# A two-block FFN and linear-attention kernel: idle products on TensorE in the waits of the first and last steps

## The chip, the cores and the metric

The kernel runs on one core of a Trainium2 chip. The metric is the device time of one execution in microseconds; the time before is the median of three runs. Engines are named as the profile names them: PE (TensorE products), PEld (its weight loads), DVE (VectorE), ACT (ScalarE), POOL (GpSimd), SP (SyncE, which here only issues DMAs).

## The reference

The input x is 8 x 1024 x 256 in f32. Three residual blocks follow one another, each behind a layer norm:

```
x = x + 0.5 * ffn(layernorm(x))
x = x + attention(layernorm(x))
x = x + 0.5 * ffn(layernorm(x))

ffn(x):       xr, xk = mu * x + (1 - mu) * x_prev        # x_prev: the row before
              out = sigmoid(xr Wr^T) * (square(relu(xk Wk^T)) Wv^T)
attention(x): q = x Wq + bq; k, v = (x Wk + bk) Wc We, (x Wv + bv) Wc We
              heads of 16, 16 query heads over 4 key heads, feature elu + 1
              causal linear attention (running sums of k v and of k), out / den
              o Wo + bo, plus x, then layer norm with gamma and beta
```

## The kernel before

**Tiles and steps.** A step works on 128 rows of two sequences at once (`p` = 0, 1), 256 channels each. There are STEPS = 32 steps: four pairs of sequences, eight row tiles each. The whole chain of a step is cut into stages, and each engine has a list of stages with a lag (`body`, for PE lines 488 to 505): at iteration i an engine does stage s for step i - lag(s). The helper `run` (line 208) writes iterations 0 to 5 out, loops over 6 to 31, and writes the last ones out again. In the written-out iterations the step number k is a Python integer, in the loop it is not, so what tests `isinstance(k, int)` is placed in the first and last iterations alone.

**Order.** Each engine works through its own queue in the order of its `body`; semaphores (`wait_ge`, `then_inc`) tie the queues together. `upto(k)` is the count that says that step k is done. A wait in PE's queue stops everything behind it there.

**PE's stages.** `ffn_T1` and `ffn_T2` (lines 353, 359) transpose the normalised rows of the first and second FFN into bank_T, `attn_T` (399) those of the attention; `ffn_K`, `ffn_R`, `ffn_V` (364 to 397) are the three FFN products, each eight of 128x256; `kv_product`, `q_product`, `k_transpose`, `state_growth`, `scores` and `attend` (405 to 475) are the attention, `output_transpose` and `output_product` its end. In the f32 products the weights are loaded for each product. Helpers `transposes` (345) and `products` (334) record lines 348 and 337. `bank_free` (340) waits until a bank's former content has been read.

**The start.** SP loads x of step 0, the FFN weights, x of step 1, then the other weights (lines 248 to 253). POOL makes the identity (860, 861), then the masks. PE waits for the identity (`consts`) and the FFN weights (`ffn_loaded`), transposes twelve blocks (300 to 305), DVE scales them to wkT, wrT, wvT (637 to 640). With the first steps PE also does the set-up of the attention weights (lines 307 to 332), and DVE `attention_weights` (643 to 658), which waits for all loads and, at line 657, for the product of line 319; the statistics of x of step 1 stand behind that in DVE's queue.

**Around attend.** Before `attend` of a step, SP copies v into a block-diagonal form: `mask_v` (three DMAs, line 271) and `place_v` (sixteen DMAs, line 278). `attend` waits for them (`v_placed`), for the masked scores (`A["A"]`, DVE) and for the states (`A["st"]`, POOL). It writes both halves of bank_B.

**Per step of the second FFN**, ACT normalises x2 (`normalise_x2`, line 534, factors from POOL), PE transposes (`ffn_T2`), ACT makes the part of the previous row (line 537), DVE mixes (line 700), PE multiplies (`ffn_K` and on). In the last two iterations nothing else is left beside this chain.

Of the kernel before, what the change touches and what calls it, by code (L numbers as in the profile page):

```python
# [9 lines left out]
P = 128  # L10
# [4 lines left out]
def macaron_program(nc, x, Wq, bq, Wk, bk, Wv, bv, Wc, We, Wo, bo, gamma, beta, W_r, W_k, W_v, mu_r, mu_k, out):  # L15
# [15 lines left out]
    B, S, D = x.shape  # L31
# [15 lines left out]
    with ctx:  # L47
        def sb(name, *shape):
            return ctx.enter_context(nc.sbuf_tensor(name, list(shape), F32))

        def sem(name):
            return ctx.enter_context(nc.semaphore(name))
# [6 lines left out]
        wkT, wrT, wvT = (sb(f"{n}T", P, CI, D) for n in ("wk", "wr", "wv"))  # L59
# [13 lines left out]
        ident = sb("ident", P, P)  # L73
# [13 lines left out]
        def ffn_buffers(n):  # L87
            f = Ffn()
            f.stats, f.mv = sb(f"{n}_stats", P, 2, 6), sb(f"{n}_mv", P, 2, 2)
            f.veps, f.rstd = sb(f"{n}_veps", P, 2), sb(f"{n}_rstd", P, 2)  # L90
            f.negm, f.nmr = sb(f"{n}_negm", P, 2), sb(f"{n}_nmr", P, 2)
            f.h = sb(f"{n}_h", P, 2, D)
            f.w = sb(f"{n}_w", P, 2, CI, 2, P + 1)
            f.carry = sb(f"{n}_carry", P, NT + 1, 2 * CI * 2)
            f.xk, f.xr = sb(f"{n}_xk", P, 2, CI, 2, P), sb(f"{n}_xr", P, 2, CI, 2, P)
            f.relu, f.ka = sb(f"{n}_relu", P, CI, 2, P), sb(f"{n}_ka", P, 2, CI, 2, P)
            f.mixed = {"xk": f.xk, "xr": f.xr}
            f.th, f.t1 = sb(f"{n}_th", P, 2, D), sb(f"{n}_t1", P, 2, D)
            f.s = {s: sem(f"{n}_{s}_done") for s in
                   ("stats", "mv", "veps", "rstd", "nmr", "h", "hTp", "w", "carry", "xk", "xr",  # L100
                    "kp", "relu", "ka", "rp", "th", "vp",
                    "t1", "y")}
            return f

        f1, f2 = ffn_buffers("f1"), ffn_buffers("f2")
# [14 lines left out]
        kbd = sb("kbd", P, NC, J, C)  # L120
        yq, eq = sb("yq", P, G, P), sb("eq", P, G, P)
# [14 lines left out]
        def psum(name, banks=1):  # L136
            return ctx.enter_context(nc.psum_tensor(name, [P, banks * 512], F32))

        bank_T, bank_K, bank_R, bank_V = (psum(n) for n in ("bank_T", "bank_K", "bank_R", "bank_V"))
        bank_A, bank_B = psum("bank_A", 2), psum("bank_B", 2)  # L140
        bank_A0, bank_A1, bank_B0, bank_B1 = (b[:, n * 512:(n + 1) * 512] for b in (bank_A, bank_B) for n in range(2))

        def by_half(bank):
# [4 lines left out]
        psK = bank_K[:, :].rearrange("q (c n) -> q c n", c=CI)  # L148
# [14 lines left out]
        wT_done, w_ready = sem("wT_done"), sem("w_ready")  # L163
        setup_pe, setup_dve = sem("setup_pe"), sem("setup_dve")
        A = {n: sem(f"a_{n}_done") for n in (
            "stats", "mv", "veps", "rstd", "nmr", "h", "hTp", "hT", "h2b", "x1b", "kvp", "qp", "yk", "vaug",
            "ek", "kf", "kTp", "kbd", "yq", "eq", "qf", "Sp", "sp", "st0", "st", "stc", "Ap", "A", "Op",
            "den", "rden", "o", "oTp", "oT", "wp", "y", "ystats", "ymv", "yveps", "yrstd", "z", "x2")}
# [35 lines left out]
        LAST = STEPS - 1  # L204
# [27 lines left out]
        def has(k):  # L232

            return not isinstance(k, int) or 0 <= k <= LAST

        def upto(k):

            return min(k, LAST) + 1 if isinstance(k, int) else k + 1
# [55 lines left out]
        def _(pe):  # L294
            mm, tr = nc.tensor.matmul, nc.tensor.transpose


            pe.wait_ge(consts, 1)
            pe.wait_ge(ffn_loaded, FFN_ALL)
            for raw, bank in ((wk_raw, bank_K), (wr_raw, bank_R), (wv_raw, bank_V)):  # L300
                for ci in range(CI):
# [5 lines left out]
            def attention_weight_transposes():  # L307

                pe.wait_ge(kv_loaded, KV_ALL)
                for n, raw in enumerate((kraw, vraw)):  # L310
                    for ci in range(CI):
                        last = tr(bank_B0[0:KV, (n * CI + ci) * P:(n * CI + ci + 1) * P], raw[:, ci, :], ident[:])
                last.then_inc(setup_pe, 1)
                tr(bank_B1[0:KV, 0:KV], wc_sb[:], ident[0:KV, 0:KV]).then_inc(setup_pe, 1)
# [19 lines left out]
            def products(out_of, lhs_of, rhs_of):  # L334

                for ci in range(CI):
                    last = mm(out_of, lhs_of(ci), rhs_of(ci), start=ci == 0, stop=ci == CI - 1)  # L337
                return last

            def bank_free(evacuated, k):  # L340

                if has(k):
                    pe.wait_ge(evacuated, upto(k))

            def transposes(ps, src, done):
                for p in range(2):
                    for ci in range(CI):
                        last = tr(ps[:, ci, p, :], src[:, p, ci * P:(ci + 1) * P], ident[:])  # L348
                last.then_inc(done, 1)
# [1 line left out]


            def ffn_T1(k, q):
                pe.wait_ge(f1.s["h"], upto(k))
                bank_free(f2.s["xk"], k - 4)
                bank_free(f2.s["xr"], k - 4)
                transposes(psT1, f1.h, f1.s["hTp"])

            def ffn_T2(k, q):
# [4 lines left out]
            def ffn_K(k, q, f, other, other_k):  # L364

                if f is f1 and isinstance(k, int) and k == 0:
                    attention_weight_transposes()
                pe.wait_ge(f.s["xk"], upto(k))
                bank_free(other.s["relu"], k + other_k)
                if f is f1 and isinstance(k, int) and k == 0:  # L370
                    pe.wait_ge(w_ready, 1)
                for co in range(CI):
                    last = products(psK[:, co, :], lambda ci: wkT[:, ci, co * P:(co + 1) * P],
                                    lambda ci: f.xk[:, q, ci].rearrange("q p t -> q (p t)"))
                last.then_inc(f.s["kp"], 1)
# [21 lines left out]
                last.then_inc(f.s["vp"], 1)  # L397

            def attn_T(k, q):
                pe.wait_ge(A["h"], upto(k))  # L400
                bank_free(f1.s["xk"], k + 1)
                bank_free(f1.s["xr"], k + 1)
                transposes(psTA, h2, A["hTp"])
# [50 lines left out]

            def attend(k, q):

                pe.wait_ge(A["A"], upto(k))
                pe.wait_ge(v_placed[q], 16 * NC * J * (k // 2 + 1))
                pe.wait_ge(A["st"], upto(k))
                bank_free(A["yq"], k)  # L460
                bank_free(A["kbd"], k)
                for p in range(2):
                    for g in range(G):
                        for n in range(NC):
                            mm(psO[n * C:(n + 1) * C, p, g * J:(g + 1) * J].rearrange("q j d -> q (j d)"),  # L465
                               am[:, p, n, g, :], vbd[:, q, p, n].rearrange("q j d -> q (j d)"),
                               start=g == 0, stop=False, skip_group_check=True, tile_position=(0, n * C))
                for g in range(G):
                    for n in range(NC):
                        for p in range(2):  # L470
                            last = mm(psO[n * C:(n + 1) * C, p, g * J:(g + 1) * J].rearrange("q j d -> q (j d)"),
                                      qf[p * KV:(p + 1) * KV, q, g, n * C:(n + 1) * C],
                                      st[p * KV:(p + 1) * KV, q, n, :], start=False, stop=g == G - 1,
                                      skip_group_check=True, tile_position=(p * KV, n * C))
                last.then_inc(A["Op"], 1)
# [12 lines left out]
            def body(stage):  # L488
                stage(ffn_V, 5, f2, f1, 3)
                stage(output_product, 3)  # L490
                stage(ffn_T2, 4)
                stage(q_product, 2)
                stage(ffn_R, 1, f1, f2, -4)
                stage(state_growth, 2)
                stage(ffn_V, 1, f1, f2, -4)
                stage(k_transpose, 2)
                stage(ffn_K, 4, f2, f1, 3)
                stage(ffn_T1, 0)
                stage(scores, 2)
                stage(ffn_R, 4, f2, f1, 3)  # L500
                stage(attend, 2)
                stage(attn_T, 1)
                stage(ffn_K, 0, f1, f2, -4)
                stage(output_transpose, 2)
                stage(kv_product, 1)
# [489 lines left out]
```

## Time and profile before

| | before |
|---|---|
| median of 3 runs | 740.22 us (738.75 to 742.8) |
| the profiled execution, its own time | 742.99 us |
| its span | 741.2 us |
| mean granted TensorE clock | 0.979 |
| PE / PEld busy | 697.4 us (94%) / 577.0 us (78%) |
| DVE / ACT / POOL busy | 497.7 / 426.5 / 362.1 us |
| DMA packets | 76172, 24.50 MB |

The span runs from the first to the last instruction. A row "128x256 f32 x8" of PE in the timeline is eight products in a row, with the time from the first start to the last end; since products are pipelined, the next group may start before that end. What stands in brackets is the time in which the engine was idle before the row, and who ended it. The granted clock is the share of full speed that the throttle granted in a stretch.

### The profile page before, as it was taken

The numbers are of one execution on the slowest core, as the hardware profiler recorded it, in microseconds if no ns is written. First come the engines' busy times: TensorE is split into PE (matmuls) and PEld (weight loads), VectorE is DVE, ScalarE is ACT, GpSimd is POOL, SyncE is SP. The second block draws the span as 40 slices with busy tenths as digits, with TensorE's granted clock in tenths as the row PEclk, the third lists the DMA queues.
The fourth block names the chain that finished last, engine by engine and source line by source line (L and its number), as shares of the span: only waits on it lengthen the run. The fifth ranks groups of instructions, "written<-read, shape, count | busy, mean of one in ns | idle before, by whom it ended". The sixth has DMA issues, their size and how long they took to land. (4 is left out here: it accounts for less than half of the span.)

```text
span 741.2 us, 23468 instructions
## 1 busy us (share of the span) xinstructions
PE 697.4 (94%) x8383; PEld 577.0 (78%) x8383; DVE 497.7 (67%) x1455; ACT 426.5 (58%) x1025; POOL 362.1 (49%) x705
## 2 busy tenths in 40 slices
PE   4667999999999999999999999999999999999865
PEld 3556878888888888888888888888888888888754
DVE  3246677667776776677767766777677767776651
ACT  2344566665666666656666666666666666665522
POOL 4243445455554554555545545555545455554431
PEclk9889899999999999999999999999999999999988
DMA  5011011111111111111111111111011111110110
GB/s 144 1 26 24 11 25 25 39 34 37 38 24 23 37 37 37 32 37 38 23 23 37 37 37 32 37 38 27 20 37 37 37 34 35 38 23 10 25 45 28
DMA packets 76172, 24.50 MB, mean 33 GB/s; under 512 B 58096, under 2 KB 76144, under 8 KB 76144
## 3 DMA queue, kind: packets, MB, share of 16 engines
q1 hardware_dynamic: 75280, 23.97, 13.4%
q8 instruction: 17, 0.28, 0.2%
q10 hardware_dynamic: 864, 0.16, 0.1%
q14 instruction: 11, 0.09, 0.0%
HBM read 10.26 MB, written 8.39 MB: 25 GB/s over the span
## 5 line engine op out<-in xcount | busy, mean ns | idle before, releaser
L337 PE MATMUL bank_K<-f_xk,wkT 128*128 128x256 f32 x512 | 128.3, 396 | 7.5 <-DVE f_xk L706 7.5
L902 POOL TENSOR_TENSOR f_negm<-f_mv,neg_one 128x2 f32<-128x2 f32 x64 | 12.6, 197 | 248.7 <-DVE f_mv L677 248.7
L337 PE MATMUL bank_R<-wrT,f_xr 128*128 128x256 f32 x512 | 130.4, 398 | 0.0
L337 PE MATMUL bank_V<-wvT,f_ka 128*128 128x256 f32 x512 | 124.4, 386 | 0.0
L337 PEld LDWEIGHTS bank_K<-f_xk,wkT 128*128 128x128 f32 x512 | 96.6, 199 | 21.8 <-DVE f_xk L706 8.2
L337 PEld LDWEIGHTS bank_R<-wrT,f_xr 128*128 128x128 f32 x512 | 94.8, 194 | 20.3 <-issue 5.3
L337 PEld LDWEIGHTS bank_V<-wvT,f_ka 128*128 128x128 f32 x512 | 92.3, 190 | 22.8 <-issue 12.8
L718 DVE SCALAR_TENSOR_TENSOR f_t<-f_th,bank_V 128x512 f32<-128x512 f32 x64 | 44.0, 687 | 78.0 <-issue 75.9
L548 ACT ACTIVATE f_w<-f_carry 128x8 f32 (+1 forms) x64 | 13.9, 218 | 101.6 <-PE bank_T L348 101.6
L423 PE MATMUL bank_B<-h2T,wkvq 128*64 128x128 f32 x1024 | 63.0, 276 | 0.0
L337 PE MATMUL bank_A<-wo_p,attnT 128*128 128x256 f32 x256 | 60.6, 379 | 0.0
L423 PEld LDWEIGHTS bank_B<-h2T,wkvq 128*64 128x64 f32 x1024 | 55.2, 137 | 5.4 <-issue 5.3
L706 DVE SCALAR_TENSOR_TENSOR f_xk<-bank_T,muk,f_w 128x256 f32<-128x256 f32 x128 | 55.3, 472 | 4.8 <-ACT f_w L551 4.8
L594 ACT ACTIVATE kbd<-bank_B,kmask 128x128 f32<-128x128 f32 x128 | 36.6, 369 | 35.3 <-PE bank_B L430 35.3
L924 POOL TENSOR_TENSOR x<-x_in,f_t 128x512 f32<-128x512 f32 x32 | 40.7, 1272 | 33.0 <-DVE f_t L718 33.0
L706 DVE SCALAR_TENSOR_TENSOR f_xr<-bank_T,mur,f_w 128x256 f32<-128x256 f32 x128 | 55.6, 476 | 0.0
L551 ACT ACTIVATE f_w<-bank_T,omur 128x256 f32<-128x256 f32 x128 | 53.8, 480 | 0.0
L337 PEld LDWEIGHTS bank_A<-wo_p,attnT 128*128 128x128 f32 x256 | 48.5, 190 | 6.5
L551 ACT ACTIVATE f_w<-bank_T,omuk 128x256 f32<-128x256 f32 x128 | 52.7, 463 | 0.0
L465 PEld LDWEIGHTS bank_B<-vbd,am 128*32 128x32 f32 x2048 | 33.3, 114 | 21.6 <-issue 21.2
L465 PE MATMUL bank_B<-vbd,am 128*32 128x68 f32 x2048 | 38.7, 230 | 11.2 <-issue 11.2
L954 POOL TENSOR_TENSOR st<-sp,st 128x204 f32<-128x204 f32 x32 | 31.7, 991 | 35.7 <-DVE sp L761 35.7
(119 smaller groups left out, 1352.3 us busy)
## 6 DMA issues: line engine op xcount, KB each, us to landing
x_in<-in_L_attn_x_dram SPq DMA_DIRECT2D x32, 256.0 KB, 2.8
vbd<-vaug SPq DMA_DIRECT2D x512, 4.0 KB, 1.8
out_dram<-x SPq DMA_DIRECT2D x32, 256.0 KB, 2.1
vaug<-vaug SPq DMA_DIRECT2D x32, 51.0 KB, 2.1
vaug<-vaug SPq DMA_DIRECT2D x32, 34.0 KB, 2.0
vaug<-vaug SPq DMA_DIRECT2D x32, 17.0 KB, 1.9
wk_raw<-in_L_ffn_W_k_dram SPq DMA_DIRECT2D x1, 256.0 KB, 3.9
wr_raw<-in_L_ffn_W_r_dram SPq DMA_DIRECT2D x1, 256.0 KB, 4.4
```

Of the source, the lines that this page charges most:

```text
L337: last = mm(out_of, lhs_of(ci), rhs_of(ci), start=ci == 0, stop=ci == CI - 1)
L423: last = mm(psQ[p * KV:(p + 1) * KV, g, :], wkvq[:, ci, (2 + g) * KV:(3 + g) * KV], h2T[:, ci, p, :], start=ci == 0, stop=ci == CI - 1, sk ...
L465: mm(psO[n * C:(n + 1) * C, p, g * J:(g + 1) * J].rearrange("q j d -> q (j d)"), am[:, p, n, g, :], vbd[:, q, p, n].rearrange("q j d -> q ...
L548: activation(columns[:, :, 0], f.carry[:, n], ACT.Copy)
L551: last = activation(f.w[:, i, ci, :, 1:], ps[:, ci], ACT.Identity, scale=omu[:, ci:ci + 1])
L594: last = activation(kbd[:, :, j, :], psKT.rearrange("q (c s) -> q c s", c=NC), ACT.Identity, scale=kmask[:, j:j + 1])
L706: last = v.scalar_tensor_tensor(out=f.mixed[name][:, q, ci], in0=ps[:, ci], scalar=mu[:, ci:ci + 1], in1=f.w[:, i, ci, :, 0:P], op0=ALU.mu ...
L718: v.scalar_tensor_tensor(out=f.t1[:], in0=f.th[:], scalar=1.0, in1=psV, op0=ALU.add, op1=ALU.mult).then_inc(f.s["t1"], 1)
L902: g_.tensor_tensor(negm[:], mv[:, :, 0], neg_one[:], ALU.mult)
L924: g_.tensor_tensor(x1[:, q], x_in[:, k % NT], f1.t1[:], ALU.add).then_inc(f1.s["y"], 1)
L954: g_.tensor_tensor(st[:, q, 1:], sp[:, 0:NC - 1], st[:, q, 0].unsqueeze(1).broadcast_to([P, NC - 1, VW]), ALU.add).then_inc(A["st"], 1)
```

## The change

It adds products of weights with themselves to PE's queue: 34 of 128x128 on the identity into bank_K, behind the wait for the identity and ahead of the wait for the weights; and products of 128x256 of a block of wkT with wkT in `ffn_T1` of step 1 (8, into bank_T), in `ffn_K` of the first FFN of step 0 (9, into bank_K), in `ffn_K` of the second FFN of steps 30 and 31 (13 each), in `attn_T` of step 0 (14, into bank_A1) and in `attend` of steps 0 and 1 (18 each, into bank_B0). Each stands ahead of the wait for the stage's own data, and where a bank has to be free or wkT has to be there, that wait is put in front of them. What they write is overwritten by the stage that follows.

```diff
--- before.py
+++ after.py
@@ -295,7 +295,18 @@
             mm, tr = nc.tensor.matmul, nc.tensor.transpose
 
 
+            def idle_products(out, weights, moving, n):
+
+                for _ in range(n):
+                    mm(out, weights, moving, start=True, stop=True, skip_group_check=True)
+
+            def fill_products(k, steps, out, n):
+
+                if isinstance(k, int) and k in steps:
+                    idle_products(out, wkT[:, 0, 0:P], wkT[:, 0, :], n)
+
             pe.wait_ge(consts, 1)
+            idle_products(bank_K[:, 0:P], ident[:], ident[:], 34)
             pe.wait_ge(ffn_loaded, FFN_ALL)
             for raw, bank in ((wk_raw, bank_K), (wr_raw, bank_R), (wv_raw, bank_V)):
                 for ci in range(CI):
@@ -351,9 +362,10 @@
 
 
             def ffn_T1(k, q):
-                pe.wait_ge(f1.s["h"], upto(k))
                 bank_free(f2.s["xk"], k - 4)
                 bank_free(f2.s["xr"], k - 4)
+                fill_products(k, (1,), bank_T[:, 0:D], 8)
+                pe.wait_ge(f1.s["h"], upto(k))
                 transposes(psT1, f1.h, f1.s["hTp"])
 
             def ffn_T2(k, q):
@@ -365,10 +377,14 @@
 
                 if f is f1 and isinstance(k, int) and k == 0:
                     attention_weight_transposes()
+                bank_free(other.s["relu"], k + other_k)
+                if f is f1:
+                    if isinstance(k, int) and k == 0:
+                        pe.wait_ge(w_ready, 1)
+                    fill_products(k, (0,), psK[:, 0, :], 9)
+                else:
+                    fill_products(k, (LAST - 1, LAST), psK[:, 0, :], 13)
                 pe.wait_ge(f.s["xk"], upto(k))
-                bank_free(other.s["relu"], k + other_k)
-                if f is f1 and isinstance(k, int) and k == 0:
-                    pe.wait_ge(w_ready, 1)
                 for co in range(CI):
                     last = products(psK[:, co, :], lambda ci: wkT[:, ci, co * P:(co + 1) * P],
                                     lambda ci: f.xk[:, q, ci].rearrange("q p t -> q (p t)"))
@@ -397,6 +413,7 @@
                 last.then_inc(f.s["vp"], 1)
 
             def attn_T(k, q):
+                fill_products(k, (0,), bank_A1[:, 0:D], 14)
                 pe.wait_ge(A["h"], upto(k))
                 bank_free(f1.s["xk"], k + 1)
                 bank_free(f1.s["xr"], k + 1)
@@ -454,11 +471,12 @@
 
             def attend(k, q):
 
+                bank_free(A["yq"], k)
+                bank_free(A["kbd"], k)
+                fill_products(k, (0, 1), bank_B0[:, 0:D], 18)
                 pe.wait_ge(A["A"], upto(k))
                 pe.wait_ge(v_placed[q], 16 * NC * J * (k // 2 + 1))
                 pe.wait_ge(A["st"], upto(k))
-                bank_free(A["yq"], k)
-                bank_free(A["kbd"], k)
                 for p in range(2):
                     for g in range(G):
                         for n in range(NC):
```

## Rows read from the trace of the kernel before

**Rows 1.** The page: the span, and in 40 slices PE's busy tenths and granted TensorE clock.

```profile
span 741.2 us, 23468 instructions
...
PE   4667999999999999999999999999999999999865
...
PEclk9889899999999999999999999999999999999988
```

**Rows 2.** The waits of PE, longest first: total us, times, longest.

```profile
PE bank_B L465 <- issue: 11.2, 4, 4.9
```

**Rows 3.** Timeline of PE, start: start us, us, what [idle before <-releaser].

```profile
8.06 1.09 PE L303 MATMUL bank_K<-ident,wk_raw 128*128 128x128 f32 x4 [8.06 <-DMA mur<-in_L_ffn_mu_r_dram]
...
10.65 1.06 PE L348 MATMUL bank_T<-ident,f_h 128*128 128x128 f32 x4
...
12.49 0.31 PE L314 MATMUL bank_B<-ident,wc_sb 64*64 64x64 f32 x1
14.46 3.78 PE L337 MATMUL bank_K<-f_xk,wkT 128*128 128x256 f32 x8 [1.66 <-DVE f_xk L706]
18.04 3.04 PE L337 MATMUL bank_R<-wrT,f_xr 128*128 128x256 f32 x8
21.01 0.33 PE L319 MATMUL bank_A<-we_sb,wcT 64*64 64x64 f32 x2
...
25.34 0.66 PE L348 MATMUL bank_T<-ident,f_h 128*128 128x128 f32 x4 [2.09 <-ACT f_h L522]
29.54 1.08 PE L348 MATMUL bank_T<-ident,h 128*128 128x128 f32 x4 [3.54 <-DVE f_xr L706]
```

**Rows 4.** Timeline of PE, 40 to 100 us.

```profile
51.35 2.04 PE L465 MATMUL bank_B<-vbd,am 128*32 128x68 f32 x64 [4.90 <-issue]
...
72.90 2.04 PE L465 MATMUL bank_B<-vbd,am 128*32 128x68 f32 x64 [4.02 <-issue]
...
95.69 1.15 PE L465 MATMUL bank_B<-vbd,am 128*32 128x68 f32 x64 [0.87 <-issue]
...
97.57 0.66 PE L348 MATMUL bank_T<-ident,h 128*128 128x128 f32 x4
98.06 1.89 PE L337 MATMUL bank_K<-f_xk,wkT 128*128 128x256 f32 x8
99.79 0.60 PE L348 MATMUL bank_A<-ident,attn 128*128 128x128 f32 x4
```

**Rows 5.** Windows of PE: stretch, length, PE busy, granted clock, DMA share, GB/s.

```profile
29.54:33.97 4.43, 4.43 (x13) 0.50 0.00 0
51.35:54.47 3.12, 3.12 (x128) 0.50 0.25 87
72.90:79.82 6.92, 6.92 (x145) 0.60 0.15 40
95.69:100.23 4.54, 4.54 (x145) 1.00 0.17 60
717.86:724.19 6.33, 6.33 (x17) 0.55 0.13 44
729.34:734.59 5.25, 5.25 (x17) 0.67 0.12 42
```

**Rows 6.** Timeline of PE, the tail.

```profile
717.86 3.78 PE L337 MATMUL bank_K<-f_xk,wkT 128*128 128x256 f32 x8 [3.22 <-DVE f_xk L706]
...
729.34 2.85 PE L337 MATMUL bank_K<-f_xk,wkT 128*128 128x256 f32 x8 [2.67 <-DVE f_xk L706]
```

**Rows 7.** Timeline of the other engines, single rows.

```profile
1.26 0.29 POOL L861 TENSOR_SCALAR_AFFINE_SELECT ident<-ident 128x128 f32<-128x128 f32 x1 [0.24 <-POOL ident L860]
...
15.84 0.48 DVE L652 COPY wkvq<-wq_raw 128x256 f32<-128x256 f32 x2
...
721.86 0.20 POOL L905 TENSOR_TENSOR f_nmr<-f_negm,f_rstd 128x2 f32<-128x2 f32 x1
...
724.88 1.08 ACT L522 ACTIVATE f_h<-x,f_nmr,f_rstd 128x256 f32<-128x256 f32 x2
```

## The prediction

> **What bounds the kernel now.** I read the page first: [rows 1] give a span of 741.2 us and a granted TensorE clock that is full almost everywhere and dips only in slices 2 to 5 and at the end. That same stretch is where PE waits. The list of PE's waits says for what: the costliest is the attention product at line 465, 11.2 us in four waits [rows 2], so the queue of PE is what I then followed in order of time.
>
> Between about 100 and 690 us PE is busy without a break (its row in [rows 1]), so PE sets the pace there and a gain at the front is carried to the end, and one at the end counts fully. Everything that matters here is in the start, the tail and the clock in both.
>
> The start [rows 3]: the first transposes wait for the weights until 8.06, the K products of step 0 wait 1.66 us for DVE's mix, the first transposes of step 1 wait 2.09 us, the h2 transposes 3.54 us. After that the attention product waits 4.90, 4.02 and 0.87 us in steps 0 to 2 [rows 4]; the rows name no engine for it, and by the code that leaves SP's sixteen placing DMAs. Their chain starts at the kv product of the step, so it moves with it. In the tail the K products of the last two steps wait 3.22 and 2.67 us [rows 6].
>
> What follows each wait runs slowly. Eight products of 128x256 take 1.73 us from start to start at full clock (98.06 to 99.79, [rows 4]), which is 0.216 each; the first eight of the run take 3.58 us (14.46 to 18.04, [rows 3]), 0.447 each: the ratio of 2.4 and 1.2 GHz, near enough, though the row of the windows has no low clock to show before the record's first change. So PE is at the low level up to somewhere in the R products of step 0 (18.04 to 21.01, 2.97 us for eight). [rows 5] show the low level again: 0.50 in 29.54 to 33.97 and in 51.35 to 54.47, 0.60 in 72.90 to 79.82, 0.55 and 0.67 in the two tail stretches, and 1.00 in the same sequence one step later (95.69 to 100.23).
>
> **The change, part by part.** It adds 127 products to PE's queue (34 of 128x128 on the identity, then 8, 9, 14, 2x18 and 2x13 of 128x256) and no DMA, nothing on another queue. The waits that were moved ahead (the bank and weight waits of K, the yq and kbd waits of attend) were passed before by the work in front: attend follows scores, which needs kbd and qf. They cost nothing. The reader has to compare each fill with its gap. Four transposes show 0.66 us but the next group starts after 0.49 (97.57, 98.06, [rows 4]), so a gap is the idle time plus 0.17.
>
> Fills at the full clock: the 8 at step 1 take 1.73 us in a gap of 2.26; the 14 take 3.02 in 3.71; the 18 take 3.89 in 5.07 and in 4.19; the 13 take 2.81 in 3.39 and in 2.84. All fit, two of them with 0.3 us or less. The 9 ahead of the first K products take 1.94 in a gap of 1.83, but that gap grows, since the transposes ahead of it get shorter (below). So the fills cost 0 by themselves if the clock is high; for the two close ones I allow 0 to 0.5 us. The 34 on the identity can start at 1.55, when POOL has made it [rows 7]. At the spacing of cold transposes (2.59 us for twelve, 0.216) they would end at 8.9, 0.84 late against 8.06. The low stretches of [rows 5] lasted 3.1 us (all of 51.35 to 54.47), 4.4 us and some 5.7 us (0.55 over 6.33 us) of work before the clock rose. Raised after 3.1 to 5.7 us of products, the 34 end at 7.1 to 8.3. I take no delay, and keep 0 to 0.84.
>
> What a held clock gives back, each from rows at both levels:
> - The twelve weight transposes and the four of step 0: 2.59 us becomes three times 0.49, saving 1.12, and another 0.37 for the last four: 1.49.
> - K and R of step 0, 14.46 to 21.01: 6.55 us becomes about 3.5 (twice 1.73 and a little), saving 3.05. The line 319 product behind them lets DVE go on to the statistics of step 1, so all that follows moves.
> - h2 transposes and K of step 1: 4.43 becomes 0.49 + 1.73, saving 2.21.
> - attend of step 0: 3.12 becomes 1.88 (95.69 to 97.57), saving 1.24.
> - attend, transposes, K and output transposes of the next step: 6.92 becomes 4.54, saving 2.38.
> - Tail, K and R of step 30: 6.33 becomes 3.5. The next transposes then wait for ACT's h, which at 724.88 now follows the tanh behind R, and could start at 722.06, when POOL's factors are there [rows 7]; they end up 2.7 earlier, not 2.83.
> - Tail, K and R of step 31: 5.25 becomes 3.5, saving 1.75; ACT's two passes from K to ka still fit beside R.
>
> Start 10.37, tail 4.45, together 14.8 us. The profiled execution itself took 742.99 us, so the same execution would take 728.2. It stands 2.8 us above the median of 740.22. If the 2.8 belongs to the recording, the median goes to 725.4; if it is time lost at the low clock, the fills remove it and the median goes to 728.2. Nothing shows which; I take the middle, **727.0 us**.
>
> One step is weaker than the others. The PE work from 8.06 to 12.8 is transposes alone, 4.7 us of them, and still the K products behind ran at 0.447 us each [rows 3], while 3.12 us of small products were enough in [rows 5]. The Trainium skill, TensorE: Matmul & The Clock Gate, in its part on PE-mode transpose, says that transposes do not count as PE work towards the full clock in the same way. By that rule the clock won at 7 us is lost again in the transposes, which is the first rival below.
>
> **The rivals.**
> 1. *The transposes lose the clock again.* The nine fills then run at 0.447, 4.0 us from about 10.4, so K starts near 14.4 as now: the 1.49 is gone, and up to as much again of K's own time. Result 728.5 to 731, say 730. For it: the slow K after 4.7 us of transposes. Against: that stretch had started low, so it doesn't tell of holding.
> 2. *One or two fills do not hold.* The clock still falls in one of the gaps of attend or in the tail, or the fills of 18 and 13, that fit by 0.3 us and 0.03 us, come late. Losing both attend stretches gives back 1.24 + 2.38: 730.6; with one of the tail's 1.75 to 2.7 added, 733. For it: four gaps must all be held.
> 3. *The start is set by another chain.* DVE's copies of wq at 15.84 [rows 7] wait for all loads; the product of line 319 would come at 21.01 - 1.49 - 3.05 = 16.5, which is also when these copies can be done, so I see no loss, but it is close. If all of the start's 10.4 us went so, only the tail would be left: 737.4, no change that a measurement can tell.
> 4. *Slower: the fills run at the low level.* A product of weights with themselves, in which the result goes nowhere, might not keep the clock up. At 0.447 us the fills need 4.0, 6.3, 8.1 (twice) and 5.8 (twice) us against gaps of 1.83, 3.71, 5.07, 4.19, 3.39 and 2.84: late by 2.2, 2.6, 3.0, 3.9, 2.4 and 3.0, with 0.84 at the start 17.9 us. The clock is high as most gaps begin and falls within them, so about half: 740 + 9 = 749, at most 758. It decides if the granted clock falls within a gap before two thirds of the fill are through. Against it: these are ordinary products, and the same form at line 337 did raise the clock in each stretch of [rows 5].
>
> **How the numbers follow.** The forecast (725 to 729.5) 0.62, rival 1 0.13, rival 2 0.12, rival 3 0.07, rival 4 0.06. Half a per cent, 3.7 us, is about what a measurement of this kernel tells from no change; so faster by more than that means under 736.5, and holds in the first three cases: 0.87. Within it is rival 3, 0.07; slower is rival 4, 0.06. The range starts at 722.5 (the lowest run before, 738.75, less 14.8 is 724.0, and 1.5 for stretches that were colder than I priced them) and goes to 734.5 (rivals 1 and 2, and both ends of the fills' overruns); rivals 3 and 4 are left out.
>
> **What would show it.** Right: the granted clock full from about 7 us to the end; K of step 0 starting near 13.0 and its eight products in 1.8 us; the product of line 319 near 16.5; the h2 transposes near 25; attend of step 0 some 6.7 us earlier than its 51.35; attend of step 1 near 65 with its fill ending just ahead; the K to R stretches of the tail in 3.5 us each, and the same PE-bound middle in between. Rival 1 shows as fill products 0.447 apart around 11 us; rival 2 as a clock of 0.5 in one of the later stretches; rival 3 as DVE waiting for loads at 14 to 16 us and long PE gaps behind; rival 4 as fills that end after the data they cover. A middle (100 to 690 us) whose length changed would make the whole argument wrong.

## The result, and the profile after

The changed kernel takes 755.22 us in the median of four runs (754.25 to 756.91), against 740.41 before (one run more than the 740.22 of the table): a ratio of 1.020, interval 1.0165 to 1.0235. It is slower by about 2%, where 727 and a gain were forecast. The profiled execution itself took 756.91 us, its span 755.2, which is 14.0 over the span before.

The page after:

```profile
span 755.2 us, 23974 instructions
...
PE 734.6 (97%) x8637; PEld 610.2 (81%) x8637; DVE 497.6 (66%) x1455; ACT 426.3 (56%) x1025; POOL 361.2 (48%) x705
...
PE   9999989999999999999999999999999999999887
...
PEclk9999999999999999999999999999999999999999
```

The same count on the page before, and its row of the K products:

```profile
PE 697.4 (94%) x8383; PEld 577.0 (78%) x8383; DVE 497.7 (67%) x1455; ACT 426.5 (58%) x1025; POOL 362.1 (49%) x705
...
L337 PE MATMUL bank_K<-f_xk,wkT 128*128 128x256 f32 x512 | 128.3, 396 | 7.5 <-DVE f_xk L706 7.5
```

Read it against [rows 1]. The clock is full in every slice: that part of the forecast came true. The count says what did not. PE has 8637 rows, and the page before had 8383: 254 more, where the change writes 127 products. **Each f32 product of the code is two rows of the trace.** I had taken one row as one product. So where the text ahead of the result calls a row "128x256 f32 x8" eight products, it is four, and `ffn_K`, `ffn_R` and `ffn_V` are four products each.

The timeline of PE after, the start and the first two attentions (start us, us, what, idle before and releaser), which answers to [rows 3, 4]:

```profile
1.60 9.81 PE L301 MATMUL bank_K<-ident 128*128 128x128 f32 x68 [1.60 <-POOL ident L879]
11.25 0.60 PE L314 MATMUL bank_K<-ident,wk_raw 128*128 128x128 f32 x4
...
13.70 4.15 PE L301 MATMUL bank_K<-wkT 128*128 128x256 f32 x18
17.69 1.89 PE L348 MATMUL bank_K<-f_xk,wkT 128*128 128x256 f32 x8
19.41 1.89 PE L348 MATMUL bank_R<-wrT,f_xr 128*128 128x256 f32 x8
21.23 0.33 PE L330 MATMUL bank_A<-we_sb,wcT 64*64 64x64 f32 x2
...
23.32 3.62 PE L301 MATMUL bank_T<-wkT 128*128 128x256 f32 x16
26.77 0.60 PE L359 MATMUL bank_T<-ident,f_h 128*128 128x128 f32 x4
27.21 6.21 PE L301 MATMUL bank_A<-wkT 128*128 128x256 f32 x28
33.26 0.60 PE L359 MATMUL bank_T<-ident,h 128*128 128x128 f32 x4
...
47.89 8.04 PE L301 MATMUL bank_B<-wkT 128*128 128x256 f32 x36
55.86 1.16 PE L483 MATMUL bank_B<-vbd,am 128*32 128x68 f32 x64
...
72.08 8.04 PE L301 MATMUL bank_B<-wkT 128*128 128x256 f32 x36
80.05 1.15 PE L483 MATMUL bank_B<-vbd,am 128*32 128x68 f32 x64
```

Line 301 is the fill. The nine ahead of K take 3.99 us (13.70 to 17.69) for 18 rows, the eight 3.45, the fourteen 6.05, the eighteen 7.97: 0.43 to 0.44 us each, at the full clock. None of the real products behind them shows an idle time any more; they come late because the fill is in front of them in the same queue. The waits had gaps of 1.83, 2.26, 3.71, 5.07 and 4.19 us, so each fill from step 1 on is late by 1.2 to 3.8. Between the fills the forecast gains can be read off: K to the small product takes 3.54 us (17.69 to 21.23) and not 6.55, so what was 3.2 us late at K is 0.2 late there.

The tail after, which answers to [rows 6]:

```profile
728.08 5.78 PE L301 MATMUL bank_K<-wkT 128*128 128x256 f32 x26
733.69 1.89 PE L348 MATMUL bank_K<-f_xk,wkT 128*128 128x256 f32 x8
...
739.46 5.78 PE L301 MATMUL bank_K<-wkT 128*128 128x256 f32 x26
745.08 1.89 PE L348 MATMUL bank_K<-f_xk,wkT 128*128 128x256 f32 x8
```

The shift against before, stage by stage, from the same rows of both traces: +3.2 us at the first transposes, +0.2 at the small product of the set-up, +3.7 at the h2 transposes, +4.5 and +7.2 at the two attentions, and +13.6 at the attention of the last step (720.34 against 706.73). At the end it is +14.0: the tail's fills cost what its clock gives back. So some 5 us are left by the start (+4.8 where K and the kv product of step 2 are through, 84.59 against 79.82), 0.4 by the tail, and almost 9 are lost in the middle, where I had expected no difference. The middle has three causes in view. Its step takes 21.26 us instead of 21.145, which is 3.0 us in 26 steps. PE stops twice, for 3.6 us together, with nothing that the profile names. And `attend` waits longer for its placing DMAs in step 2 (1.69 us, 0.87 before) and in the last step (2.13, 1.41 before), 1.5 us together; no run takes this third cause apart. The list of PE's waits after (total us, times, longest):

```profile
PE bank_B L483 <- DMA vbd<-vaug: 3.8, 2, 2.1
...
PE bank_T L359 <- issue: 1.8, 1, 1.8
PE bank_B L489 <- issue: 1.8, 1, 1.8
```

The first row is attend's wait for the placing DMAs, the 11.2 us of [rows 2] cut to 3.8. The other two lie in the middle of a group (after the first of four transposes, and after 33 of 64 rows of state products), where the code has no wait.

### The profile page after: what moved, and what is told of

It is laid out like the page before. It is cut to its first block, busy times and chain, and to the rows that moved or that the text cites. A ratio compares the mean times of both kernels' runs of the same rounds, so it can differ in the third digit from the quotient of the medians.

```text
span 755.2 us, 23974 instructions
## 1 busy us (share of the span) xinstructions
PE 734.6 (97%) x8637; PEld 610.2 (81%) x8637; DVE 497.6 (66%) x1455; ACT 426.3 (56%) x1025; POOL 361.2 (48%) x705
## 4 chain that ended last, share of the span: by engine, by line
PE 94%; SPq 3%; issue 1%; DVE 1%; DMA 0%; ACT 0%; POOLq 0%; POOL 0%; ACTq 0%
PE bank_R L348 15%; PE bank_V L348 15%; PE bank_K L348 14%; PE bank_B L440 8%; PE bank_A L348 7%; PE bank_T L359 7%; PE bank_B L483 5%; PE bank_A L468 4%; PE bank_B L348 4%; PE bank_B L489 3%; PE bank_K L301 3%; SPq L278 3%; PE bank_B L456 2%; PE bank_B L301 2%; PE bank_A L359 2%
## 5 line engine op out<-in xcount | busy, mean ns | idle before, releaser
L348 PE MATMUL bank_R<-wrT,f_xr 128*128 128x256 f32 x512 | 127.3, 391 | 0.0
L348 PE MATMUL bank_K<-f_xk,wkT 128*128 128x256 f32 x512 | 121.1, 379 | 0.0
L348 PEld LDWEIGHTS bank_R<-wrT,f_xr 128*128 128x128 f32 x512 | 92.2, 189 | 19.0 <-issue 5.3
L348 PEld LDWEIGHTS bank_K<-f_xk,wkT 128*128 128x128 f32 x512 | 92.5, 190 | 12.3
L948 POOL TENSOR_TENSOR x<-x,f_t 128x512 f32<-128x512 f32 x32 | 40.5, 1266 | 14.4 <-DVE f_t L736 14.4
L583 ACT ACTIVATE f_relu<-bank_K 128x512 f32<-128x512 f32 x64 | 37.4, 585 | 17.1 <-PE bank_K L348 17.1
```

What stands on the lines that cost most here:

```text
L583: activation(f.relu[:].rearrange("q c p t -> q (c p t)"), bank_K[:, :], ACT.Relu).then_inc(f.s["relu"], 1)
L948: g_.tensor_tensor(x3[:, q], x2[:, q], f2.t1[:], ALU.add).then_inc(f2.s["y"], 1)
```

## The experiments

Twelve runs. The time before, measured beside them, was 738.7 to 739.5 us.

**Halved fills.** Of each fill half is left: if a product costs twice what I took, half of them is the change that I had priced.

```diff
-idle_products(bank_K[:, 0:P], ident[:], ident[:], 34)
+idle_products(bank_K[:, 0:P], ident[:], ident[:], 17)
 # T1 8 -> 4, K of step 0 9 -> 4, K of the tail 13 -> 6, attn_T 14 -> 7, attend 18 -> 9
```

> The change with every fill halved (17 on the identity, then 4, 4, 7, 9, 9, 6, 6). Theory P (price): a 128x256 product in f32 is two rows of the trace, so it costs 0.43 us and not 0.22, and the fills of the change overran their gaps by 3.2 to 4.8 us each; halved they fit, the clock still holds, and the gains forecast (10.4 us at the start, 4.4 in the tail) come through, less some 3 us for the new order of waits in the loop: 730 to 733 us. Rival C (code): the loss is the length of the new code and its loading, not the fills; then half of the products leaves about half of the loss, 746 to 750 us. Rival H (hold): half a gap of fill no longer holds the clock; then low stretches return and the time is near 740.

Measured: 733.53 us (731.66 to 734.32), ratio 0.991 (0.988 to 0.994). Theory P came out, though 0.5 us above its range of 730 to 733; C (746 to 750) and H (near 740) fell.

**Only the new order of the waits.** All counts set to 0.

> The change with no added product at all, only its new order of waits in ffn_T1, ffn_K and attend. In the loop the step of the changed kernel is 21.26 us against 21.145, with 0.09 of it between the K products and the transposes of ffn_T1. Theory W: the order of the waits costs that in each of 26 steps, 3.0 us: 743.4 us, and the loop's step is 21.26 again. Rival: the 0.11 us comes from elsewhere (data later, code); then 740.4 and a step of 21.145, which is also what my prediction said of the moved waits (they cost nothing).

Measured: 744.14 us, ratio 1.0067 (1.0043 to 1.009); the loop's step is 21.26 (attend starts at 117.10, 138.36, 159.63). The moved waits are not free: they cost 4.8 us here, of which the loop's steps are 3.0.

**Halved fills, old waits.** The same as the first, and

```diff
 def ffn_T1(k, q):
-    bank_free(f2.s["xk"], k - 4)
-    bank_free(f2.s["xr"], k - 4)
     fill_products(k, (1,), bank_T[:, 0:D], 4)
     pe.wait_ge(f1.s["h"], upto(k))
+    bank_free(f2.s["xk"], k - 4)
+    bank_free(f2.s["xr"], k - 4)
 # ffn_K and attend likewise; attend has a second wait for yq ahead of its fill in steps 0 and 1,
 # and ffn_K of step 0 keeps the weight wait ahead of its fill
```

> Halved fills and the old order of waits in all steps. Theory P with W: the forecast of the prediction comes true, 727 to 729 us, loop step 21.145. If the waits cost nothing: the same as e1_half. Rival C: 746 to 750; rival H: near 740.

Measured: 731.64 us (729.4 to 732.72), ratio 0.988 (0.984 to 0.992), 2.6 us above the upper end of what was expected; the same kernel run again (below) gave 728.99. The timeline of PE in it:

```profile
7.96 0.66 PE L314 MATMUL bank_K<-ident,wk_raw 128*128 128x128 f32 x4 [0.36 <-DMA mur<-in_L_ffn_mu_r_dram]
...
10.47 1.99 PE L301 MATMUL bank_K<-wkT 128*128 128x256 f32 x8
12.68 1.99 PE L348 MATMUL bank_K<-f_xk,wkT 128*128 128x256 f32 x8 [0.22 <-DVE f_xk L726]
...
16.33 0.32 PE L330 MATMUL bank_A<-we_sb,wcT 64*64 64x64 f32 x2
...
24.88 0.63 PE L359 MATMUL bank_T<-ident,h 128*128 128x128 f32 x4 [0.52 <-DVE f_xr L726]
...
61.90 4.15 PE L301 MATMUL bank_B<-wkT 128*128 128x256 f32 x18
65.99 1.15 PE L485 MATMUL bank_B<-vbd,am 128*32 128x68 f32 x64
...
86.93 0.65 PE L491 MATMUL bank_B<-st,qf 64*32 64x68 f32 x39
89.96 0.44 PE L491 MATMUL bank_B<-st,qf 64*32 64x68 f32 x25 [2.37 <-issue]
```

The real groups of the start wait for their data again, by 0.2 to 0.5 us: the fills fit. The attention of step 1 follows its fill at once, so that one only just fits. K at 12.68, the small product at 16.33, the h2 transposes at 24.88 are the places that the prediction named (13.0, 16.5, 25). The last row is a stop inside the attention of step 2; the kernel before has none.

**Full fills, old waits.**

> The full fills of the change, the old order of waits. Theory P with W: 755.2 less 3.0, so 751.5 to 753, with the fills' overruns unchanged. If the waits cost nothing: 755.

Measured: 750.79 us, ratio 1.016 (1.012 to 1.020), just under the range. With the old waits, halving the fills is worth 19.2 us (731.64 against 750.79).

**Where a stop inside a group comes from.** The third kernel with 13 products on the identity in place of 17.

> e3_half_old_waits with 13 instead of 17 products on the identity: 16 instructions of PE's queue fewer (8 product rows and 8 weight loads) ahead of everything. In e3 PE stops for 2.37 us in the attention of step 2, between the 39th and the 40th row of the state products (line 491), while a 16 KB instruction transfer is under way. Theory C1: that stop is PE's next block of instructions arriving late, so its place is fixed by the count of instructions: it moves 8 product rows later, behind the 47th. Rival: it is a wait for data or the bank (states, placing DMAs), so it stays where it is or moves with the time. Total within 1.5 us of e3's 731.6.

Measured: 731.35 us, a single execution. The stop in it:

```profile
86.31 0.72 PE L491 MATMUL bank_B<-st,qf 64*32 64x68 f32 x47
89.33 0.36 PE L491 MATMUL bank_B<-st,qf 64*32 64x68 f32 x17 [2.31 <-issue]
```

39 rows before, 47 now: it moved by the eight rows (four products) that were taken out 80 us earlier. So its place is fixed by the count of instructions. In the third kernel one transfer of the queue for instructions starts in 87 to 88 us, and the stop lasts until 89.96. Such a transfer starts within 3 us ahead of both stops of the change too (in 102 to 103 and in 145 to 147 us). In the kernel before, the change and the third kernel that queue moves nothing between 210 and 660 us, and in no run does a stop of over 0.25 us inside a group lie behind 161 us. The Trainium skill, Runtime: NRT & Kernel Launch, on instruction fetch, says that an engine's instructions come in blocks of 16 KB, 256 of them, and that this is mostly hidden. The size agrees: the page after counts 19 transfers and 0.31 MB on that queue. The hiding does not hold at these places: the attention is 256 instructions (128 product rows and their weight loads) in less than 2 us, and PE stopped 2.37 us in it. That the block is late because PE uses its instructions up so fast is a reading of this, not tested by itself.

**Which moved wait costs.** The kernel before with the two bank waits of `ffn_T1` ahead of that for h, nothing else.

> The kernel before with nothing but the waits of ffn_T1 in the new order (the two bank waits ahead of the wait for h). If that one order costs the 0.11 us per loop step: loop step 21.25 us, total 742 to 743. If it comes from ffn_K or attend: 21.145 and the time of before.

Measured: 742.46 us, ratio 1.0038 (1.0017 to 1.0058). One of its steps, the K products of the second FFN and the transposes behind them:

```profile
150.71 1.89 PE L337 MATMUL bank_K<-f_xk,wkT 128*128 128x256 f32 x8
152.58 0.65 PE L348 MATMUL bank_T<-ident,f_h 128*128 128x128 f32 x4
```

and the same place before:

```profile
132.62 1.89 PE L337 MATMUL bank_K<-f_xk,wkT 128*128 128x256 f32 x8
134.40 0.63 PE L348 MATMUL bank_T<-ident,f_h 128*128 128x128 f32 x4
```

1.87 us from start to start against 1.78. With that the step is 21.27 (134.91 to 156.18), so this one order gives the whole 0.11 us, in each of 26 looped steps 3.0 us. The traces show where the time goes. Of the three waits the one that ends last is that for DVE's xr of the second FFN, which has to be read out of bank_T; ACT's h was ready 2.7 us before. The last xr and the weight loads of the transposes, before and then with the new order:

```profile
133.38 0.87 DVE L706 SCALAR_TENSOR_TENSOR f_xr<-bank_T,mur,f_w 128x256 f32<-128x256 f32 x2
134.37 0.42 PEld L348 LDWEIGHTS bank_T<-ident,f_h 128*128 128x128 f32 x4 [0.26 <-issue]
...
151.47 0.87 DVE L706 SCALAR_TENSOR_TENSOR f_xr<-bank_T,mur,f_w 128x256 f32<-128x256 f32 x2
152.57 0.42 PEld L348 LDWEIGHTS bank_T<-ident,f_h 128*128 128x128 f32 x4 [0.38 <-issue]
```

From the end of xr to the first weight load it is 0.12 us before (134.25 to 134.37) and 0.23 with the new order (152.34 to 152.57): the 0.11 us. In the old order the wait for xr stands last, in the new one the wait for h comes behind it and still has to be worked through, though h is there. That fits, but no run takes it apart.

**Fewer instructions for the same filling.** The third kernel with fills of 128x512 over the whole bank, about half as many.

```diff
-idle_products(out, wkT[:, 0, 0:P], wkT[:, 0, :], n)
+idle_products(out, wkT[:, 0, 0:P], wkT[:].rearrange("q c d -> q (c d)"), n)
 # T1 2, K of step 0 2, K of the tail 3, attn_T 3, attend 4
```

> e3 with its fills made of 128x512 products (2, 2, 3, 3, 4 in place of 4, 4, 6, 7, 9; 17 on the identity as before): about the same time of PE in each gap from half of the instructions. Theory C1: up to the attention of step 2 there are 72 instructions fewer, so the block boundary leaves the attention (36 product rows later is in the K products behind it, where PE takes 0.22 us a row and not 0.013) and the stop of 2.4 us and the low clock behind it (1.5 us) shrink or go: 727 to 729. Rival: the stop belongs to the data, 731.6 as e3.

Measured: 731.63 us (729.39 to 732.17), ratio 0.990 (0.987 to 0.992). In the profile the stop is gone from the attention of step 2; the median is that of the narrow fills. The 727 to 729 expected was missed.

**Only the products on the identity (17).**

> The kernel before plus only the 17 products on the identity; no other fill, old waits. Theory P: the clock rises at about 6 us, the transposes run at 0.11 us each and K and R of step 0 at full clock: K at 13.0 and the line 319 product near 16.5, 4.5 us earlier than before; later gaps cost what they did: 735 to 736. Rival T (transposes do not count as work): the clock is lost again before K at 13, so only 1.5 us are gained: 738 to 739.

Measured: 740.79 us, ratio 1.002 (0.9999 to 1.0041). Both theories missed. Windows of it (stretch, length, busy PE, PEld, DVE, ACT, POOL, granted clock, DMA share, GB/s):

```profile
7.84:10.35 2.51, 2.51 (x23) 2.18 (x21) 1.88 (x3) 0.57 (x3) 1.93 (x9) 1.00 0.90 172
12.59:17.90 5.31, 5.31 (x17) 4.11 (x17) 2.06 (x8) 1.23 (x2) 1.10 (x2) 0.68 0.26 81
```

The transposes keep the full clock, and it falls after the gap of 2.23 us behind them, in K. Against the profile before, the small product is 3 us earlier (17.90, before 21.01). In this profile that is lost again by stops of the kind just shown, one of 0.93 us at 138.60 and one of 1.84 at 160.56. But the 3 us are measured against a slow start. In the run with only the order of `ffn_T1` changed, whose start is the old one, K of step 0 ran at the full clock by itself:

```profile
14.30 1.99 PE L337 MATMUL bank_K<-f_xk,wkT 128*128 128x256 f32 x8 [1.65 <-DVE f_xk L706]
...
17.96 0.33 PE L319 MATMUL bank_A<-we_sb,wcT 64*64 64x64 f32 x2
```

There the small product starts at 17.96, and in the two tail runs below, also without a fill at the start, at 19.81 and 19.23. So a front fill without the next ones is worth nothing that these runs can show.

**The tail alone**, halved (6 and 6) and in full (13 and 13).

> The kernel before with only the tail's fills, halved (6 and 6), old waits: nothing of PE's queue is moved before step 30. Theory P: 6 x 0.43 = 2.6 us fit in gaps of 3.39 and 2.84, the K to R stretches fall to 3.5 us each, the tail gives its 4.4 us: 735, ratio 0.994. Rival H: the clock still falls in the gap: 737 to 739.

> The same with the change's own 13 and 13: 5.6 us each against 3.39 and 2.84, late by 2.2 and 2.8, which the full clock's 2.7 and 1.75 just pay: 0.5 us slower than before to equal, 739.5 to 740.5, and 5 us slower than e9_tail_half. Rival C (the loss is in the code's length): the tail's 14 more products cost next to nothing, so within 1 us of e9.

Measured: 736.92 us, ratio 0.998 (0.9961 to 1.0), and 741.65, ratio 1.0036 (1.0018 to 1.0054). The difference, 4.7 us against the 5 expected, is what seven products more in each of two gaps cost; rival C fell. Against the time before both missed: the halved fills gain 1.8 us where 4.4 was expected, and the full ones lose 3.0 where at most 0.5 was. The number of the halved ones is nearly that of rival H, but its reason is not there: in the profiled execution the clock holds.

```profile
716.00 1.99 PE L348 MATMUL bank_K<-f_xk,wkT 128*128 128x256 f32 x8 [0.63 <-DVE f_xk L726]
```

From K of step 30 to the end of the span it takes 18.9 us, 23.3 before. But the tail without fills is not always so slow. The K products of step 30 and 31 in the run with only the identity's products:

```profile
718.18 1.99 PE L348 MATMUL bank_K<-f_xk,wkT 128*128 128x256 f32 x8 [3.22 <-DVE f_xk L726]
...
726.89 3.58 PE L348 MATMUL bank_K<-f_xk,wkT 128*128 128x256 f32 x8 [2.67 <-DVE f_xk L726]
```

Behind the same gap of 3.22 us as in [rows 6] K runs at the full clock (1.99 us, 3.78 before). Whether a gap costs the clock differs from execution to execution, and the one profiled before was an unlucky one, at its start as at its end: the attention of step 2 begins at 95.69 us in it, and at 92.55, 93.81 and 94.07 in the three runs with the old start (the order of `ffn_T1` and the two tails).

**Wide and narrow fills side by side.** The kernels of the seventh and third run again.

> The kernel of e7_wide_half again, beside the one of e3 on the same chip. In the two profiles the stop of 2.4 us in the attention of step 2 was there with narrow fills and gone with wide ones, yet the medians were equal (731.63 and 731.64). If the stop is worth its length: 2 to 4 us below e12_half_again. If it only moves to another place (another block late): equal within 1 us.

> The kernel of e3_half_old_waits again: 731.6, ratio to before 0.988; see e11_wide_again for what the difference tells.

Measured: wide 731.8 us (731.13 to 733.44), ratio 0.991 (0.988 to 0.993), narrow 728.99 (728.05 to 729.48), ratio 0.986 (0.983 to 0.989). Wide is 2.8 us slower, not faster. The stops in the timeline of the wide one:

```profile
48.38 1.56 PE L348 MATMUL bank_K<-f_xk,wkT 128*128 128x256 f32 x6 [0.84 <-issue]
...
132.04 0.43 PE L491 MATMUL bank_B<-st,qf 64*32 64x68 f32 x21 [1.26 <-issue]
```

The stop has not gone: one is now in the K products behind the first attention, one in the first pass of the loop, 2.1 us together, where the narrow one has 1.82. Of the 2.4 us between the two profiled executions 1.3 arise between the first two attentions, where the first of these stops lies, and 1.0 in the last two steps, where `attend` waits longer for its data (0.33 and 1.86 us, narrow none and 1.29). Why it waits longer there stays open. That the narrow kernel gave 731.6 in one series and 729.0 in another is open too, but the two profiles show where: in the first the first attention began 1.1 us later, and its stop of 2.37 us was followed by a low clock (0.50 in 92 to 93 us), while in the second a stop of 1.82 was not.

The narrow kernel is the best version found: 7.7 and 9.7 us under the kernel before in its two series, and 24 to 26 under the change.

## Why the prediction was wrong

**The step that failed: the price of a fill product.** The prediction said "eight products of 128x256 take 1.73 us", "0.216 each", and from it "all fit". The row has x8, but `ffn_K` writes four products: two blocks of output by two of input. The trace counts two rows for each f32 product, and the 512 rows of the page were 256 products of the code. A fill product costs 0.43 us. The same slip is in the 34 on the identity: a product there takes two rows of 0.216 at the low level, not one (a transpose is one row, and I read the price off transposes); they ended 3.2 us late, not 0 to 0.84. With the right price the sum of that paragraph is 3.9 us in a gap of 1.83, 3.4 in 2.26, 6.0 in 3.71, 7.8 in 5.07 and in 4.19, 5.6 in 3.39 and in 2.84. The rows for it were all there: 8383 rows against a count in the code would have told. The Trainium skill, FP8 and Floating Point Precision, says under TensorE Precision Notes that true FP32 takes four passes through the array. An estimate from it, with one column in each cycle of 2.4 GHz, is 4 x 256 columns in 0.427 us; the trace agrees with 0.43. Half of the fills shows that the idea works at the right price: with the change's own order of waits 733.5 us, with the old one 729.0 to 731.6, inside the stated range of 722.5 to 734.5, if above the 727.

**The moved waits "cost nothing": wrong,** by 3.0 us in the loop, all of it from `ffn_T1`, whose waits the prediction's list does not even name. With all waits moved and no fill it was 4.8 us (3.2 to 6.7 by the interval), with those of `ffn_T1` alone 3.0 (1.3 to 4.3); whether the 1.8 between them are real stays open. I had asked who waits longer, and not what the order does to a queue that bounds the kernel.

**The middle keeps its length: wrong** too. Besides the waits, added instructions shift the places at which PE stops, and the change met stops of 1.85 and 1.76 us, and 1.5 us more of waiting for the placing DMAs. No term or rival had that.

**The clock: right in the change, too dear in the kernel before.** It holds through all fills (0.999 in the mean) and the stretches got the lengths that I took: 3.54 for 3.5, 1.88 for attend, 4.54, and 3.45 twice in the tail. But the 14.8 us were priced from one execution that had lost the clock in more places than others do: K of step 0 took 1.99 us in another with the same start, not 3.78.

**The choice between 725.4 and 728.2.** The 2.8 us by which the profiled execution stood above the median were time at the low clock, as far as the starts and tails of the other runs tell; then the absolute sum, 728.2, was the one to take, and the better series of the halved fills is 729.0.

**The rivals.** The first (transposes lose the clock) did not occur: they ran at 0.109 a row with the clock full. That they held the clock says nothing yet of raising it, but another run does. In the run with the tail's full fills, whose start is the old one, PE does nothing but transposes up to here:

```profile
7.67 1.09 PE L314 MATMUL bank_K<-ident,wk_raw 128*128 128x128 f32 x4 [7.67 <-DMA mur<-in_L_ffn_mu_r_dram]
...
10.92 0.38 PE L323 MATMUL bank_B<-ident,kraw 128*64 128x128 f32 x2
11.13 0.38 PE L323 MATMUL bank_B<-ident,vraw 128*64 128x128 f32 x2
```

From 10.92 they are 0.105 us apart, where they were 0.22 at 7.67; in the kernel before the same two were 0.215 apart (11.50 to 11.93). So transposes alone raised the clock. The sentence that the prediction cites from the Trainium skill, TensorE: Matmul & The Clock Gate, PE-mode transpose, that transposes do not count as PE work in the same way, is not borne out here, and the slow K of [rows 3] was no sign of it. The second rival did not occur in the change, and the kernel with only the identity's products does not test it. The third did not occur. The fourth gave the sign and a time near (749), for a reason that is false: the fills were late, but at the full clock. Its lateness sums were almost those of the real price, since the low level also costs twice.

## What to carry to other kernels

Before a duration is multiplied by a count, the count in the row must be matched with the count in the code: f32 products are two rows each here. A fill is in front of the real work in its queue, so it has to be shorter than the gap under all conditions; with the same order of waits, twice the products turned a gain of 1.2% to 1.4% into a loss of 1.6%. Waits inside a loop that bounds the kernel are better not moved for the sake of a fill that runs in written-out steps only, and a gain of two or three microseconds is to be looked for in the runs, not in one profile.

## What was not expected of the hardware

- PE stops of 1.3 to 2.4 us in the middle of dense small products; one of them moved by exactly the eight product rows that were removed far ahead of it.
- The order of three waits ahead of one group of transposes costs 0.11 us per step: 0.23 us instead of 0.12 from the end of the last datum to the first weight load.
- Transposes alone brought PE to the full clock (0.105 us apart from 10.92 us on, in one run).
- A gap of 3.22 us ahead of K of step 30 was followed by the low clock in one execution and by the full clock in another.
